# Two quantized 3x3 convolutions with batch norms on 8 cores: VectorE's u sums and GpSimd's sums take turns, and the last piece of the first convolution is combined and measured bank by bank

### What is the reference?

```python
def _qconv(x, w):                      # 3x3, stride 1, padding 1
    xq = _quant_ste(x, 8)              # round(x / max|x| * 127) / 127 * max|x|
    wq = _quant_ste(w, 8)
    return jax.lax.conv_general_dilated(xq, wq, (1, 1), ((1, 1), (1, 1)), dimension_numbers=('NCHW', 'OIHW', 'NCHW'))

def _bn(x, gamma, beta):               # mean and variance over batch and image
    mean = jnp.mean(x, axis=(0, 2, 3), keepdims=True)
    var = jnp.var(x, axis=(0, 2, 3), keepdims=True)
    return (x - mean) * jax.lax.rsqrt(var + EPS) * gamma[None, :, None, None] + beta[None, :, None, None]

identity = x                           # (32, 128, 56, 56) float32
out = jax.nn.relu(_bn(_qconv(x, w1), gamma1, beta1))
out = _bn(_qconv(out, w2), gamma2, beta2)
return jax.nn.relu(out + identity)
```

### What was edited?

Around the u sums each engine now waits for the other. VectorE's u sum of half h of image p (p > 0) also waits until GpSimd has made column sum 0 (h = 0) or column sums 1 and 2 (h = 1) of image p; GpSimd waits for the u sum of half 1 of image p before sums 0 and 1, and for that of half 0 of image p + 1 before sum 2. In the last piece of the last image TensorE signals after the first of the two banks, and VectorE combines and measures each bank by itself; the largest values get one more column (`tops`), and the statistics keep their places.

```diff
--- before.py
+++ after.py
@@ -185,7 +185,7 @@
         spread = u_room[:, P + 3 * POS:P + 6 * POS]
         ident = u_room[:, P + 6 * POS:2 * P + 6 * POS]
         x_last = u_room[:, 2 * P + 6 * POS:2 * P + 6 * POS + N2]
-        by_image = sb("by_image", [P, 3 * B + B * CH], F32)
+        by_image = sb("by_image", [P, 3 * B + B * CH + 1], F32)
         triples = by_image[:, 0:3 * B].rearrange("p (b s) -> p b s", s=3)
         tops = by_image[:, 3 * B:]
         stats2 = by_image[:, 0:6 * B].rearrange("p (b s) -> p b s", s=6)
@@ -242,6 +242,8 @@
         rows_done = sem("rows_done")
         cols_done = sem("cols_done")
         own_done = sem("own_done")
+        last_half_done = sem("last_half_done")
+        last_half_combined = sem("last_half_combined")
         rows_out = sem("rows_out")
         cols_out = sem("cols_out")
         summed = sem("summed")
@@ -410,10 +412,13 @@
             add_cols(0, 1)
             add_cols(0, 2)
             for p in range(B):
+
+                pool.wait_ge(u_ready, 2 * p + 2)
                 add_shared(p, 0)
                 add_shared(p, 1)
                 if p + 1 < B:
                     add_cols(p + 1, 0)
+                    pool.wait_ge(u_ready, 2 * p + 3)
                 add_shared(p, 2)
                 if p + 1 < B:
                     add_cols(p + 1, 1)
@@ -508,7 +513,9 @@
                 pe.wait_ge(q_ready, 2 * p + c // 2 + 1)
                 if g >= 2:
                     pe.wait_ge(combined, g - 1)
-                own_bank(g, 1)
+                mm = own_bank(g, 1)
+                if g == B * CH - 1:
+                    mm.then_inc(last_half_done, 1)
                 own_bank(g, 0).then_inc(own_done, 1)
 
             pe.wait_ge(cols_out, len(NESTED))
@@ -753,6 +760,7 @@
                 dve.wait_ge(q_ready, 2 * p + h + 1)
                 if p > 0:
                     dve.wait_ge(rows_done, 2 * (p - 1) + h + 1)
+                    dve.wait_ge(v12_ready, 3 * p + 2 * h + 1)
                 first = PAIRS * h + 1
                 nc.vector.tensor_tensor(u[:, h], q[:, p % 2, first:first + PAIRS - 1:2, :],
                                         q[:, p % 2, first + 1:first + PAIRS:2, :], ALU.add).then_inc(u_ready, 1)
@@ -766,6 +774,23 @@
                     dve.wait_ge(summed, nested(g - 1))
                 nc.vector.tensor_tensor_reduce(y1_chunk(g), own_psum[:, g % 2], y1_chunk(g),
                                                1.0, LOWEST, ALU.add, ALU.max, tops[:, g:g + 1]).then_inc(combined, 1)
+
+            def combine_last(k):
+
+                g = B * CH - 1
+                if k == 1:
+                    dve.wait_ge(last_half_done, 1)
+                    dve.wait_ge(rows_out, 2 * B)
+                    dve.wait_ge(summed, len(NESTED))
+                else:
+                    dve.wait_ge(own_done, g + 1)
+                here = y1_chunk(g)[:, k]
+                nc.vector.tensor_tensor_reduce(here, own_psum[:, g % 2, k], here, 1.0, LOWEST, ALU.add, ALU.max,
+                                               tops[:, g + k:g + k + 1]).then_inc((combined, last_half_combined)[k], 1)
+                dve.wait_ge((combined, last_half_combined)[k], (g + 1, 1)[k])
+                op = nc.vector.bn_stats(stats[:, (B - 1) % 2, 2 * (CH - 1) + k, :], here)
+                if k == 0:
+                    op.then_inc(counted, 1)
 
             def count(g):
                 p, c = divmod(g, CH)
@@ -813,6 +838,10 @@
             add_half(0, 1)
             for g in range(B * CH):
                 p, c = divmod(g, CH)
+                if g == B * CH - 1:
+                    combine_last(1)
+                    combine_last(0)
+                    break
                 combine(g)
                 if g >= B * CH - CH + len(BY_ACT):
                     count(g)
```

### What does the profiler show before the change?

How to read it: one execution, slowest core, us unless ns; L and a number is a source line. 1 busy time by engine, 2 the same in 40 slices (tenths; PEclk the granted TensorE clock), 3 DMA queues, 4 the chain that set the end, 5 groups by cost and what they waited for, 6 DMA issues and landing times.

```text
span 616.4 us, 9178 instructions; the slowest of 8 cores (611.4 to 616.4 us)
## 1 busy us (share of the span) xinstructions
PE 402.4 (65%) x3365; PEld 226.6 (37%) x3365; DVE 530.6 (86%) x833; ACT 274.7 (45%) x288; POOL 284.1 (46%) x206
## 2 busy tenths in 40 slices
PE   0000000000999999999999999999999998788730
PEld 0000000000444545454545545454545556555520
DVE  1189997777879999999999999999999977667676
ACT  0000000000274746474746565656565556656646
POOL 3000000000198888888888888888888710000000
PEclk9999999999999999999999999999999999989975
DMA  8999999999316999999999970000000069999989
GB/s 238 325 340 345 344 345 337 347 339 337 128 66 193 314 318 321 298 317 312 318 315 320 308 239 1 1 1 2 1 0 2 23 196 327 332 336 336 332 330 334
DMA packets 18475, 148.22 MB, mean 240 GB/s; under 512 B 2176, under 2 KB 3712, under 8 KB 8064
## 3 DMA queue, kind: packets, MB, share of 16 engines
q1 hardware_dynamic: 17568, 146.26, 71.4%
q10 hardware_dynamic: 864, 1.39, 0.8%
HBM read 113.92 MB, written 33.72 MB: 240 GB/s over the span
## 4 chain that ended last, share of the span: by engine, by line
DVE 52%; PE 19%; DMA 15%; issue 7%; ACT 2%; SPq 1%; POOL 1%; another core or an unknown queue 0%; ACTq 0%; DVEq 0%; POOLq 0%
DVE ring L774 15%; DVE ring L767 14%; PE psum L538 12%; DMA ring<-x 11%; DVE u L757 11%; DVE ring L699 6%; PE psum L467 5%; DMA ring<-gamma_rows 4%; ACT ring L637 2%; SPq L333 1%; DVE by_image L788 1%; PE psum L451 1%; POOL ring L405 1%; POOL ring L397 1%; DVE taps_and_x L902 0%
## 5 line engine op out<-in xcount | busy, mean ns | idle before, releaser
L490 PE MATMUL psum<-q,taps_and_x 128*128 128x392 f16 x1152 | 218.1, 337 | 1.3 <-DVE by_image L767 0.9
L405 POOL TENSOR_TENSOR ring<-ring 128x784 f32<-128x784 f32 x96 | 180.2, 1878 | 48.9 <-ACT ring L597 48.9
L397 POOL TENSOR_TENSOR ring<-q 128x420 f16<-128x420 f16 x96 | 98.4, 1038 | 160.4 <-ACT q L571 160.4
L571 ACT ACTIVATE q<-ring,numbers 128x1680 uint16<-128x1680 f32 (+1 forms) x64 | 108.2, 1692 | 120.4 <-DVE numbers L742 120.4
L490 PEld LDWEIGHTS psum<-q,taps_and_x 128*128 128x128 f16 x1152 | 110.4, 96 | 91.3 <-issue 2.6
L774 DVE BATCH_NORM_STATS2 ring<-ring 128x6 f32<-128x392 f32 x252 | 129.3, 551 | 0.1
L767 DVE CUSTOM_DVE_ANT_1 ring<-psum,ring 128x784 f32<-128x784 f32 x128 | 121.0, 945 | 3.6 <-POOL ring L405 3.6
L699 DVE TENSOR_REDUCE ring<-ring 128x1 f32<-128x3136 f32 x29 | 97.8, 3416 | 15.8 <-DMA ring<-x 15.8
L451 PE MATMUL psum<-w_t 128*128 128x384 f16 x91 | 18.4, 346 | 111.8 <-DVE ring L736 110.9
L467 PE MATMUL psum<-u,taps_and_x 128*128 128x392 f16 x384 | 78.1, 338 | 18.6 <-DVE u L757 18.6
L757 DVE TENSOR_TENSOR u<-q 128x812 f16<-128x812 f16 x64 | 86.7, 1355 | 1.4 <-ACT q L571 1.4
(11 more groups left out here) (96 smaller groups left out, 139.9 us busy)
## 6 DMA issues: line engine op xcount, KB each, us to landing
ring<-x SPq DMA_DIRECT2D x46, 1568.0 KB, 36.8
y_spill<-ring SPq DMA_DIRECT2D x17, 1568.0 KB, 7.7
ring<-y_spill SPq DMA_DIRECT2D x15, 1568.0 KB, 24.7
ring<-x SPq DMA_DIRECT2D x12, 392.0 KB, 24.5
ring<-x_own SPq DMA_DIRECT2D x3, 1568.0 KB, 34.1
out<-ring SPq DMA_DIRECT2D x12, 392.0 KB, 4.0
ring<-y_spill SPq DMA_DIRECT2D x2, 784.0 KB, 7.4
ring<-w ACTq DMA_DIRECT2D x2, 576.0 KB, 21.5
```

The source lines that it names most:

```text
L397: nc.gpsimd.tensor_tensor(v12[:, c], rows[:, :, 0:W2], rows[:, :, HELD:HELD + W2], ALU.add).then_inc(v12_ready, 1)
L405: nc.gpsimd.tensor_tensor(y1_part(p, c // 2, c % 2), y1_part(p, c // 2, 1), cols[:, (n - 1) % 2:(n - 1) % 2 + 1].broadcast_to([P, 2, CN]), ...
L490: mm = pe.matmul(own_psum[:, g % 2, k], w1_t[:, ODD_ROW * r + 5 * ky + tap, :], q[:, p % 2, first:first + PAIRS - 1:2, at:at + W2], start= ...
L571: nc.scalar.activation(pixels(p, lo, hi), pixels_in(p, lo, hi), ACT.Identity, bias=v("raised"), scale=v("x_steps")).then_inc(q_ready, 1)
```

### How long did it take before?

| what | value |
|---|---|
| time, median of 3 (lowest to highest) | 618.23 us (617.66 to 618.28) |
| the profiled execution's own time, and its span on the slowest core | 618.34 us, 616.4 us |
| spans of the cores | 611.4 to 616.4 us |
| busy in the span: VectorE (DVE), TensorE (PE), GpSimd (POOL), ScalarE (ACT) | 86%, 65%, 46%, 45% |
| the first convolution | from about 166 us to about 497 us of the span |
| busy from 200 to 480 us: DVE, PE, POOL, ACT | 280.0, 263.6, 236.2, 167.9 us of 280 |
| TensorE's granted clock from 200 to 480 us | 1.00 of full speed |
| chain that ended last, by line: bn_stats (L774), combine (L767), u sums (L757) | 15%, 14%, 11% of the span |

### Did it help?

The kernel now needs 1.7% less time.

The kernel takes 607.91 us with the change (606.86 to 608.92, 4 runs) against 618.25 us before (617.66 to 619.98), a ratio of 0.983 (95% interval 0.980 to 0.985). The profiled execution has a span of 607.1 us on its slowest core.

A forecast was written before the change was run, and what follows sets the result against it. The prediction took the ring of turns between GpSimd and VectorE as the new limit: 8.31 + 1.12 = 9.43 us plus four handoffs, less overlap, 9.8 us per image; 31 x (10.17 - 9.8) = 12 us gained, so 606 us, range 599 to 616 us.

The forecast's parts named there:

- long u sums: First convolution: u sums of 1.14 and 1.63 us are short ones (0.56 us) waiting, VectorE blocked, for GpSimd's sum to end.
- The ring of turns: First convolution: GpSimd and VectorE alternating around u sums becomes the new limit, 9.8 us per image instead of 10.17 us.
- four passages: Handoffs between GpSimd and VectorE in each image of the first convolution, estimated at 0.1 to 0.15 us each.
- 0.1 us of overlap: Taken off each image's time because VectorE and GpSimd already overlap the ends of neighbouring operations.
- VectorE's need: First convolution: without the u sums' waiting, VectorE needs at most 8.5 us per image and is no longer the limit.
- The sum: Total gain forecast over the first convolution: 31 images x (10.17 - 9.8) = 12 us.
- The last piece: End of the first convolution: bank by bank, four shorter VectorE operations replace three longer ones; given no gain.
- stiffness: Strongest other side: 0.3 us handoffs, or GpSimd waiting for ScalarE's copies, make the ring 10.6 us, 631 us; slower: 0.13.
- the 0.6 us per image: First convolution: TensorE, idle for 16 of 280 us, can give about this much, so it allows 9.8 us.

### Why was the prediction right, and what it didn't see?

The forecast was 606 us (599 to 616); 607.91 us was measured.

**The main cause** of the gain is that GpSimd stands still while VectorE makes a u sum (the sum of neighbouring rows). Before, a u sum took 1.14 and 1.63 us in the two halves of an image, because it arrived while one of GpSimd's sums of 1.85 us ran and was held until that had ended, with VectorE blocked. After, from 200 us on, all of them take 0.56 to 0.58 us, and an image takes 9.83 us instead of 10.17 us. With GpSimd's waits for the u sums put in alone the kernel took 597.3 us, against 617.8 us without; with VectorE's wait for the column sums alone it took 619.9 us, and its u sums still took 1.13 and 1.64 us.

**The mechanism, step by step.** The prediction read the long u sums as short ones that wait for GpSimd's running sum to end, from two u sums that ended 0.45 us behind it. That held wherever a u sum met a GpSimd instruction: 0.44 us behind a column sum in the kernel with GpSimd's waits alone, and 0.44 us behind a half with GpSimd's sums cut into two instructions each, without any turns. That last kernel took 593.75 us: the hold ends with the instruction that runs, so shorter instructions hold VectorE for less. The Trainium skill states this in "SBUF — State Buffer", section "SBUF: two separate sides": a VectorE operation with two SBUF inputs and a GpSimd operation that reads SBUF share a port pair by "an exclusive lock, not a bandwidth split", held for the whole instruction. The traces agree: the held u sums ended 0.44 to 0.45 us behind the instruction that held them, whatever its length. A combine, which takes one input from PSUM and one from SBUF, isn't held: in the kernel before one ran from 303.68 to 304.64 us, wholly within one of GpSimd's sums (303.54 to 305.48 us). Which property of the u sum makes it take part, its two inputs in SBUF or its 16-bit form, no run here separates.

**The ring of turns.** The prediction put an image at GpSimd's sums (8.31 us), two u sums (1.12 us) and four passages of 0.1 to 0.15 us, less 0.1 us of overlap: 9.8 us. Measured: GpSimd's stretches of 3.61 us (sum 2 and two column sums) and 4.56 us (sums 0 and 1 and a column sum) are 8.17 us, the u sums 0.58 + 0.56 = 1.14 us, the passages 0.08 + 0.22 + 0.09 + 0.13 = 0.52 us: 9.83 us. The 0.22 us are no passage; there VectorE's own work was the last to end, which the prediction hadn't expected. The three real passages came to 0.30 us, at the low end of what three of 0.1 to 0.15 us would be, so part of the close agreement is luck: VectorE's work filled the place of the fourth.

**VectorE's need** was put at 8.5 us per image at most. It is busy for 242.28 of 270 us after, so 9.83 x 242.28 / 270 = 8.8 us. The term was too small by 0.3 us, without effect on the sum, as VectorE stood idle for the remaining 1.0 us. The rows of VectorE show where the 0.3 us are: the four combines of an image take 3.89 us instead of 3.77 us, and at each of its two gaps per image the operation behind no longer starts some 0.08 us before the one ahead has ended.

**The sum.** 31 x (10.17 - 9.83) is 10.5 us; the aggregate at the end of the first convolution came 11.7 us earlier on the core profiled, and the medians differ by 10.3 us. 12 us were forecast, rounded up from 31 x 0.37 = 11.5 us. Over the eight cores it came 11.8 us earlier on average. That is more than 10.5 us mainly because some images of the kernel before, between 210 and 262 us, took up to 10.86 us (10.21 us on average over 29 images, against 9.83 us after); the prediction took 10.17 us for all of them, and why those were longer is left open. To this extent it is luck that 12 us lies so near.

**The last piece** was given nothing, as VectorE is busy right up to it. With the turns alone and the old last piece the kernel took 606.2 us, and from the last u sum to the aggregate it took 10.55 us, against 10.75 us with the new one. So the new last piece gained nothing and cost VectorE 0.2 us.

**What wasn't seen:** the two kinds of wait aren't of one value. The prediction priced the turns as one ring and named their stiffness only as a risk, of 631 us if it went badly. Stiffness was there, and it costs 9 us: with both engines waiting, and the old last piece, the kernel takes 606.2 us, with GpSimd's waits alone 597.3 us. Where VectorE arrives before the column sum has ended, it is held anyway and finishes its u sum 0.44 us behind the column sum's end; told to wait by a semaphore it starts 0.13 us behind that end and needs 0.58 us, 0.71 us in all. So the ring that the prediction took as the new limit is partly made by the change itself. TensorE had more to give, too, than the 0.6 us per image that the prediction read from its idle time: with GpSimd's sums in halves an image took 9.41 us, 0.76 us less than before, at a granted clock of 1.00 in all of these kernels. TensorE busy for 102.0 of 102 us, as with GpSimd's waits alone, was not its limit: with the sums in halves it did 587 matmuls in such a stretch instead of 579.

### What carries over to other kernels?

Where a VectorE operation with an uneven duration ends a fixed time behind another engine's instruction, read the excess as blocked time, and price its removal by the ring of waits that replaces it, not by the busy time that goes (42 us of busy time went here, 10 us of time). Let the engine with slack wait by a semaphore, and leave the engine that sets the pace to the hold itself: here a second wait in the other direction cost 9 of 20.5 us. Cutting the holding instruction in two, without any wait, gave more than either, 24 us, for a sum that grew from 1.85 us to two halves of about 1.0 us.

### What did the runs show of the hardware that was not expected?

- A u sum that is held by a GpSimd instruction finishes 0.44 us behind that instruction's end, less than its own 0.56 us: some 0.12 us of its time seem to pass while it is held. With GpSimd's sums in halves, one that started 0.12 us before a column sum's end took 0.56 us, no longer than alone. A semaphore in place of the hold cost 0.27 us more.
- The hold works the other way too: in the kernel before, two column sums, the first of which started while a held u sum was finishing, took 2.15 us together, against 1.80 us with the change.
- Cutting a sum of GpSimd in two cost little: two halves of 1.00 to 1.02 us for one of 1.85 us.
